# Semaphore sets by turns, spare matrix products, and attention operands in runs of eight

## The edit

Sixty semaphores are taken once, as two sets of thirty. A stage takes its semaphores from the set whose turn it is; at its start ScalarE clears and raises again those that the stage before used, outside of any block. The blocks of SyncE for raising and clearing are gone. A norm issues 11 products of 128 x 512 whose results nobody reads, once five chunks are centered; a router issues 5 before it waits for its loads. In the first attention the columns of the weights are reordered on the host, so that a token's row holds each component's eight pixels side by side, and each copy of q, k and v is split into one instruction per component that reads and writes runs of eight.

```diff
--- before.py
+++ after.py
@@ -81,7 +81,7 @@
 
 
     def __init__(self, env, name, stack):
-        self.nc, self.name, self.stack, self.blocks, self.taken = env.nc, name, stack, ExitStack(), []
+        self.env, self.nc, self.name, self.stack, self.blocks, self.taken = env, env.nc, name, stack, ExitStack(), 0
 
     def sb(self, n, shape, dt=F32):
         return self.stack.enter_context(self.nc.sbuf_tensor(f"{self.name}_{n}", shape, dt))
@@ -91,14 +91,17 @@
 
     def sems(self, names, suffix=""):
 
-        s = {n: self.stack.enter_context(self.nc.semaphore(f"{self.name}_{n}{suffix}")) for n in names.split()}
-        self.taken += s.values()
-        with self.nc.Block() as block:
-            @block.sync
-            def _(sp):
-                for sem in s.values():
-                    sp.sem_inc(sem, ONE)
-        return s
+        env = self.env
+        if not self.taken:
+
+            env.turn = 1 - env.turn
+            for sem in env.sets[1 - env.turn][0:env.used[1 - env.turn]]:
+                self.nc.scalar.sem_clear(sem)
+                self.nc.scalar.sem_inc(sem, ONE)
+        names = names.split()
+        first, self.taken = self.taken, self.taken + len(names)
+        env.used[env.turn] = self.taken
+        return {n: env.sets[env.turn][first + i] for i, n in enumerate(names)}
 
     def block(self):
         return self.nc.Block()
@@ -115,13 +118,36 @@
         st = Tools(env, name, stack)
         yield st
         st.blocks.close()
-        if st.taken:
-
-            with env.nc.Block() as block:
-                @block.sync
-                def _(sp):
-                    for sem in st.taken:
-                        sp.sem_clear(sem)
+
+
+SET = 30
+
+
+def first_sets(env):
+
+    nc = env.nc
+    env.sets = [[env.ctx.enter_context(nc.semaphore(f"set{k}_{i}")) for i in range(SET)] for k in range(2)]
+    env.turn, env.used = 0, [0, 0]
+    with nc.Block() as block:
+        @block.sync
+        def _(sp):
+            for sem in env.sets[0] + env.sets[1]:
+                sp.sem_inc(sem, ONE)
+
+
+def last_sets(env):
+
+    with env.nc.Block() as block:
+        @block.sync
+        def _(sp):
+            for sem in env.sets[0] + env.sets[1]:
+                sp.sem_clear(sem)
+
+
+def keep_busy(nc, env, ps, n):
+
+    for _ in range(n):
+        nc.tensor.matmul(ps, env.ident[:, :], env.X[:, 0:8, :].rearrange("p t c -> p (t c)"), start=True, stop=True)
 
 
 def norm_stage(env, name, eps, xT, renorm=False, std2_all=None, steps=None):
@@ -218,6 +244,9 @@
 
         @block.tensor
         def _(pe):
+            pe.wait_ge(s["centered"], ONE + 5)
+            keep_busy(nc, env, psT[1][:, 512:1024], 11)
+
             def chunk(i, k, first):
 
                 pe.wait_ge(s["normed"], ONE + i + 1)
@@ -776,13 +805,13 @@
                     a = 0 if r < 2 else H - K
                     sp.dma_start(raw_k[p, INNER:, :], image("k")[:, a:a + K, :]).then_inc(s["k_in"], 16)
 
-                sp.wait_ge(s["planar_q"], ONE + 1)
+                sp.wait_ge(s["planar_q"], ONE + LR)
                 for r in range(RB):
                     p = slice(r * IMG, (r + 1) * IMG)
                     a = INNER_START[r] - E
                     sp.dma_start(raw_va[p], image("v")[:, a:a + FIRST, :]).then_inc(s["va_in"], 16)
 
-                sp.wait_ge(s["planar_k"], ONE + 2)
+                sp.wait_ge(s["planar_k"], ONE + 2 * LR)
                 for r in range(RB):
                     p = slice(r * IMG, (r + 1) * IMG)
                     a = INNER_START[r] - E
@@ -840,14 +869,17 @@
                         exps(r + 1, 1 - parity)
 
                 act.wait_ge(s["k_in"], ONE + 8 * 16)
-                nc.scalar.activation(k[:, 0:SUB].rearrange("p r c x -> p r x c"), raw_k[:, 0:SUB].rearrange("p r (x c) -> p r x c", c=LR), ACT.Copy).then_inc(s["planar_k"], 1)
+                for c in range(LR):
+                    nc.scalar.activation(k[:, 0:SUB].rearrange("p r c (t x) -> p c r t x", x=8)[:, c], raw_k[:, 0:SUB].rearrange("p r (t c x) -> p c r t x", c=LR, x=8)[:, c], ACT.Copy).then_inc(s["planar_k"], 1)
                 act.wait_ge(s["va_in"], ONE + 4 * 16)
-                nc.scalar.activation(v[:, 0:FIRST].rearrange("p r c x -> p r x c"), raw_va.rearrange("p r (x c) -> p r x c", c=HD), ACT.Copy).then_inc(s["planar_va"], 1)
-                act.wait_ge(s["planar_va"], ONE + 1)
+                for c in range(HD):
+                    nc.scalar.activation(v[:, 0:FIRST].rearrange("p r c (t x) -> p c r t x", x=8)[:, c], raw_va.rearrange("p r (t c x) -> p c r t x", c=HD, x=8)[:, c], ACT.Copy).then_inc(s["planar_va"], 1)
+                act.wait_ge(s["planar_va"], ONE + HD)
                 for kr in range(K):
                     draw(0, 0, kr)
                 act.wait_ge(s["vb_in"], ONE + 8 * 16)
-                nc.scalar.activation(v[:, FIRST:].rearrange("p r c x -> p r x c"), raw_vb.rearrange("p r (x c) -> p r x c", c=HD), ACT.Copy).then_inc(s["planar_vb"], 1)
+                for c in range(HD):
+                    nc.scalar.activation(v[:, FIRST:].rearrange("p r c (t x) -> p c r t x", x=8)[:, c], raw_vb.rearrange("p r (t c x) -> p c r t x", c=HD, x=8)[:, c], ACT.Copy).then_inc(s["planar_vb"], 1)
                 exps(0, 0)
                 row(0, 0)
                 with act.Fori(0, 5) as m:
@@ -964,18 +996,19 @@
                     for j, b in cols:
                         nc.vector.tensor_tensor(table[:, t, 1, :, j], b, table[:, t, 0, :, j], ALU.subtract).then_inc(s["tabled"], 1)
                 dve.wait_ge(s["q_in"], ONE + 8 * 16)
-                nc.vector.tensor_scalar(q[:, :, :, :].rearrange("p r c x -> p r x c"), raw_q.rearrange("p r (x c) -> p r x c", c=LR),
-                                        SCALE, None, ALU.mult).then_inc(s["planar_q"], 1)
+                for c in range(LR):
+                    nc.vector.tensor_scalar(q[:, :, :, :].rearrange("p r c (t x) -> p c r t x", x=8)[:, c], raw_q.rearrange("p r (t c x) -> p c r t x", c=LR, x=8)[:, c], SCALE, None, ALU.mult).then_inc(s["planar_q"], 1)
                 dve.wait_ge(s["k_in"], ONE + 8 * 16)
-                nc.vector.tensor_copy(k[:, SUB:].rearrange("p r c x -> p r x c"), raw_k[:, SUB:].rearrange("p r (x c) -> p r x c", c=LR)).then_inc(s["planar_k"], 1)
-                dve.wait_ge(s["planar_q"], ONE + 1)
-                dve.wait_ge(s["planar_k"], ONE + 2)
+                for c in range(LR):
+                    nc.vector.tensor_copy(k[:, SUB:].rearrange("p r c (t x) -> p c r t x", x=8)[:, c], raw_k[:, SUB:].rearrange("p r (t c x) -> p c r t x", c=LR, x=8)[:, c]).then_inc(s["planar_k"], 1)
+                dve.wait_ge(s["planar_q"], ONE + LR)
+                dve.wait_ge(s["planar_k"], ONE + 2 * LR)
                 dve.wait_ge(s["tabled"], ONE + 1 + 3 * 6)
                 for kr in range(K):
                     scores(dve, 0, 0, 0, kr)
                 largest(dve, ch, 0, 0)
                 shift(dve, 0, 0)
-                dve.wait_ge(s["planar_vb"], ONE + 1)
+                dve.wait_ge(s["planar_vb"], ONE + HD)
                 row(0, 0)
                 with dve.Fori(0, 5) as m:
                     for odd in range(2):
@@ -1212,6 +1245,7 @@
 
             @block.tensor
             def _(pe):
+                keep_busy(nc, env, ps[:, 0:512], 5)
                 pe.wait_ge(s["loaded"], ONE + n_loads * 16)
                 for h, (a, b) in enumerate(parts):
                     for g in range(a, b):
@@ -2985,10 +3020,12 @@
         env.blanked = ctx.enter_context(nc.semaphore("blanked"))
         env.spared = ctx.enter_context(nc.semaphore("spared"))
         env.put = [ctx.enter_context(nc.semaphore(f"put{b}")) for b in range(2)]
+        first_sets(env)
         setup_stage(env)
         for name in stages or STAGES:
             STAGES[name](env)
         store_stage(env, out)
+        last_sets(env)
 
 
 def lstm_layer(env):
@@ -3042,6 +3079,10 @@
         for e in range(NE):
             full[[h * NE + e, LOW + h * NE + e], h, e] = 1.0
     out["full_select"] = full
+    for n, c in (("q", LR), ("k", LR), ("v", HD)):
+        for name in ("L0_conv_W" + n, "L0_conv_b" + n):
+            w = out[name]
+            out[name] = np.ascontiguousarray(w.reshape(w.shape[:-1] + (8, c)).swapaxes(-1, -2).reshape(w.shape))
     out["centre"] = np.kron(np.eye(2), np.eye(C) - 1.0 / C).astype(np.float32)
     out["gelu_ln_gT"] = np.ascontiguousarray(out.pop("L3_ffn_ln_g").T)
     out["gelu_ln_bT"] = np.ascontiguousarray(out.pop("L3_ffn_ln_b").T)
```

## The computation

```python
def _ln_c(v, eps=1e-06):
    m = jnp.mean(v, axis=-1, keepdims=True)
    s = jnp.var(v, axis=-1, keepdims=True)
    return (v - m) / jnp.sqrt(s + eps)

def _L0_conv_ref(x, Wq, bq, Wk, bk, Wv, bv, rpb, Wp, bp):
    ...
    q = (x @ Wq + bq).reshape(B, nh, H, W, lr) * scale
    k = (x @ Wk + bk).reshape(B, nh, H, W, lr)
    v = (x @ Wv + bv).reshape(B, nh, H, W, hd)
    ...
    k_win = k[:, :, idx_h][:, :, :, :, idx_w]
    v_win = v[:, :, idx_h][:, :, :, :, idx_w]
    attn = jnp.einsum('bhijc,bhikjlc->bhijkl', q, k_win)
    ...
    attn = jax.nn.softmax(attn.reshape(B, nh, H, W, K * K), axis=-1)
    ...
x = x + _L0_conv_ref(_ln_c(x), ...)
```

## Where the time went without the edit

| what | before |
|---|---|
| median of 3 runs | 4008.72 us |
| profiled execution | 4015.16 us, span 4013.4 us |
| PE busy | 2787.5 us (69%) |
| DVE busy | 2342.5 us (58%) |
| ACT busy | 1334.7 us (33%) |
| mean granted TensorE clock | 0.843 of full speed |

### Profiler output for the unedited kernel

How to read it: one execution, slowest core, us unless ns; L and a number is a source line. 1 busy time by engine, 2 the same in 40 slices (tenths; PEclk the granted TensorE clock), 3 DMA queues, 4 the chain that set the end, 5 groups by cost and what they waited for, 6 DMA issues and landing times. The chain is left out here.

```text
span 4013.4 us, 52965 instructions
## 1 busy us (share of the span) xinstructions
PE 2787.5 (69%) x16925; PEld 1455.4 (36%) x16926; DVE 2342.5 (58%) x2776; ACT 1334.7 (33%) x1818; POOL 573.3 (14%) x767
## 2 busy tenths in 40 slices
PE   3299999999937644000999992789846385498997
PEld 2145454454426523000333330566622344222222
DVE  4698888888644645400666665577763714455554
ACT  2311111111024322000555552455633201377775
POOL 0000000000000002776455552100000100000000
PEclk9599999999969975555999996799968696699998
DMA  4600000000020009301000002000000000100001
GB/s 79 131 3 2 5 5 2 5 5 3 5 38 0 0 15 71 77 26 40 24 28 28 29 27 73 12 0 0 0 8 0 14 0 1 27 0 0 0 0 32
DMA packets 157660, 81.66 MB, mean 20 GB/s; under 512 B 126242, under 2 KB 147284, under 8 KB 156436
## 3 DMA queue, kind: packets, MB, share of 16 engines
q1 hardware_dynamic: 144148, 66.79, 8.8%
q0 software_dynamic: 13440, 13.99, 1.1%
HBM read 45.90 MB, written 34.84 MB: 20 GB/s over the span
## 5 line engine op out<-in xcount | busy, mean ns | idle before, releaser
L887 PE MATMUL na_psO<-xT,ident 128*128 128x448 f32 x1470 | 611.8, 573 | 63.9 <-DVE xT L697 63.9
L1899 DVE SCALAR_TENSOR_TENSOR gated_hid<-gated_psL,gated_undo,gated_sl 128x512 f32<-128x512 f32 x280 | 209.9, 750 | 413.1 <-ACT gated_sl L1857 407.4
L887 PEld LDWEIGHTS na_psO<-xT,ident 128*128 128x128 f32 x1470 | 294.8, 203 | 358.8 <-issue 267.2
L2926 DVE TENSOR_TENSOR gelu_hid<-gelu_gate,gelu_act 128x896 f32<-128x896 f32 x224 | 244.0, 1092 | 224.3 <-PE gelu_psY L2836 120.9
L693 DVE TENSOR_TENSOR xT<-na_sc,na_v 128x2800 f32<-128x2800 f32 x105 | 322.5, 3071 | 49.5 <-PE na_psO L887 39.6
L2894 ACT ACTIVATE gelu_act<-gelu_psU,gelu_b,gelu_undo 128x896 f32<-128x896 f32 x224 | 245.1, 1097 | 105.1 <-PE gelu_psU L2853 104.9
L1857 ACT ACTIVATE gated_sl<-gated_psU,gated_undo 128x512 f32<-128x512 f32 x280 | 192.4, 687 | 238.3 <-PE gated_psL L1781 238.3
L1731 POOL DMA_INDIRECT gated_y_rows<-gated_yr,gated_to x224 | 215.7, 963 | 214.8 <-DVE gated_yr L1889 161.7
L815 ACT ACTIVATE na_sc<-na_psS 128x392 f32<-128x392 f32 x105 | 52.1, 497 | 579.8 <-PE na_psS L875 579.8
L1781 PE MATMUL gated_psU<-gated_xs,gated_w 128*128 128x512 f16 x672 | 203.7, 385 | 34.1 <-DVE gated_hid L1899 33.3
L1529 POOL DMA_INDIRECT gated_sorted_x<-gated_in_rows,gated_in_seat x196 | 209.2, 1067 | 117.4 <-issue 62.2
(11 more groups left out here) (505 smaller groups left out, 4746.4 us busy)
## 6 DMA issues: line engine op xcount, KB each, us to landing
gated_sorted_x<-gated_in_blank SPq DMA_DIRECT2D x1, 7392.0 KB, 25.0
gated_xr<-gated_sorted_x SPq DMA_DIRECT2D x56, 132.0 KB, 2.1
gated_out_y<-gated_y_rows SPq DMA_DIRECT2D x14, 448.0 KB, 4.7
gated_y_rows<-gated_yr,gated_to POOLq DMA_INDIRECT x224, 2.1
na_rows_o<-na_turned SPq DMA_DIRECT2D x60, 56.0 KB
na_rows_v<-na_qkv_rows SPq DMA_DIRECT2D x14, 224.0 KB, 3.2
xT<-na_rows_v SPq DMA_DIRECT2D x8, 392.0 KB, 15.5
gated_sorted_x<-gated_in_rows,gated_in_seat POOLq DMA_INDIRECT x196, 2.2
```

The lines of the kernel that those rows point to most:

```text
L887: last = nc.tensor.matmul(psO[parity][:, 0:HD * W], env.ident[:, :], ring[b][:, l].rearrange("p c j -> p (c j)"), start=(kr == 0 and l == ...
L1899: nc.vector.scalar_tensor_tensor(hid[k][j][:, :], psL[j % 2][:, :], undo3[:, :], sl[j % 2][:, :], ALU.mult, ALU.mult).then_inc(s["prod"], 1)
L2926: nc.vector.tensor_tensor(hid[k % 2][:, :, :], gate[(t * NE + e) % 2][:, :, :], act_out[k % 2][:, :, :], ALU.mult).then_inc(s["prod"], 1)
```

## Timing with the edit

Faster: a run takes 1.7% less time than it did.

The changed kernel takes 3943.27 us, the median of 4 runs from 3936.23 to 3946.46, against 4010.01 us for the kernel before in the same comparison. The ratio is 0.9832, 95% interval 0.9815 to 0.9849, so 66.7 us are gone. It is the fastest of the four, and the profiled one of before (4015.16 us) was longer than any of the four runs before, so the two traces differ by 79.2 us, 12 us more than the medians.

What follows compares the result with a forecast made beforehand. Every stage sits between barriers of all engines, so what lengthens a boundary lengthens the kernel. Boundaries 48, attention's head 10, norms 7 and routers 2 sum to 67 us off 4008.7, say 3943 us, range 3922 to 3968.

Steps and rivals of the forecast that it cites:

- The boundaries between stages: All-engine barriers with SyncE's clears and increments at some 32 boundaries: 52 us removed, net 48 us.
- the split: Of the 52 us at the boundaries, 1 us each for two barriers over some 32, and 20 us for clears and increments.
- The 0.06 us for one: Cost per further clear on SyncE, read from VectorE's idle time before the sign norm and the lstm norm.
- The returned part: Sixty increments at the kernel's start and sixty clears at its end give back about 4 us.
- ScalarE's new work: At stage starts ScalarE clears and refills the old set while others work; it is seldom wanted first.
- The feared case: ScalarE's clears and increments delay each stage's first ScalarE work, spare products still run: 4025 us; chance of slower 0.03.
- The attention's head: Two ScalarE copies into v, in runs of eight, fall to 6.5 and 7.5 us; with k about 10 us.
- The spare products: TensorE at its upper clock for the transposes: 7 us in seven norms, 1 us in each of two routers.
- If the clock lasts over the gap: Condition in the norms, on the gap behind the spare products: up to 2 us each, half taken, 7 us.

## Looking back

### Why the prediction was right

**The sum.** 3943 us were predicted and 3943.3 measured, with 67 and 66.7 us taken off. The direction and the order of the terms were right, but the match to a microsecond is luck: 4008.7 less 67 is 3941.7 and was rounded to 3943, the boundaries were put 5 us too high and the rest about 9 us too low, and the three parts, each made alone, add up to 70.6 us and not 66.7. In the traces of all three parts the attention's rows were shorter too, by 3 to 9 us that no term of the forecast names (last paragraph here).

**The boundaries between stages are the main cause.** The forecast was 52 us removed and 4 returned, 48 net. With the two sets of semaphores alone the kernel took 3964.9 instead of 4007.8 us, 43.0 us off; the idle stretches between 24 pairs of neighbouring stages fell from 55.7 to 13.0 us, and with three more around the gated experts from 81.1 to 32.8, by 48.3 us. What the forecast had wrong is the split: it gave 1 us to the two barriers of each boundary (32 us) and 20 us to the clears and increments. With the two barriers put back into the changed kernel only 17 us came back in the medians (21 by the ratios), and the 24 stretches grew by 17.3 us, 0.33 us a barrier; the other 25.5 us of these stretches were the clears and increments that SyncE did in single file. The 0.06 us for one, read off two idle times of 1.9 and 1.5 us, was good: in the trace of before they stand 56 to 59 ns apart, and 324 clears and 324 increments at this price are some 37 us by themselves. The step that failed was to put 1 us on the barriers by guess and 20 us on the rest, where the counts and that price would have given the rest. The two errors cancelled, which is luck too: 52 us were forecast as removed, and some 51 us were found (48.3 in the 27 stretches and 1.5 at each end).

**The returned part.** 4 us were forecast for the sixty increments at the start and sixty clears at the end. The first norm starts 2.1 us later, and the stretch behind the last expert stage is 1.6 us longer: 3.7 us. Both are net of a boundary that got 1.5 us shorter. The sixty increments alone moved the first load from 1.2 to 4.5 us, and from the end of the store to the end of the kernel it is now 13.1 us instead of 9.9: 6.5 us in all, before the 3 us that those two boundaries gave. So the term was put too low, and the count of 3.7 us fits it only because the two boundaries are counted with it.

**ScalarE's new work.** It was said to be hidden, and with the sets alone the head, the norms and the routers each kept their length in sum within 0.5 us. The feared case of over 3 us a stage did not come: the 323 clears of 41 ns, each with its increment, follow one another 98 to 99 ns apart, at most 27 at the start of one stage (2.6 us), and run while the other engines have begun.

**The attention's head.** 10 us were forecast, of which most by two copies of v at 6.5 and 7.5 us. They took 5.33 and 6.07 us instead of 10.14 and 11.83, and with the runs of eight alone the head shortened by 11.1 us, the kernel by 14.7. The mechanism is the one named: TensorE and VectorE waited for ScalarE to finish these copies. Before, the second copy ended at 188.7 us, ScalarE's exponentials of the first row stood right behind it until 192.5, and VectorE, idle for 8.4 us, started its first weighing at 192.6. Only the size of a copy was off. The plain copy's price (0.92 us for 896 elements) gives 5.5 and 6.4 us for 5376 and 6272 elements; the forecast stood 1 us above that for each, without a row for it, and eight calls turned out to cost no such extra. What of the 14.7 us goes beyond the head is not settled: in the same trace the attention's rows were 9.0 us shorter. The Trainium skill, SBUF — State Buffer, in its note on SBUF cachelines, says that lines are of 16 bytes and that each access that crosses to a new line pays. The trace agrees in direction: with steps of 224 bytes on the written side 5376 elements took 1.89 ns each, in runs of 32 bytes 0.99 ns, calls included.

**The spare products.** 7 us in seven norms and 1 us in each of two routers were forecast, 9 in sum; alone they took 12.9 us off. In that trace the norms and routers lost 11.1 us and the attention's rows 3.1 us. The terms were mis-sized both ways. The routers gave 6.7 us in the trace: 98 passes need 21.1 us when TensorE comes to them idle and 17.3 us when it comes warm, and VectorE waits for exactly these. The norms gave 4.4 us. "If the clock lasts over the gap" was the right condition and decided norm by norm. In the changed kernel five norms have no gap and their transposes run at 109 to 118 ns from the first on (222 ns before), but the products overrun, and in all five the first transpose starts 0.4 to 1.0 us late behind them. The first norm has a gap of 3.8 us and gained nothing (38.87 against 38.88 us). The last one has a gap of 2.5 us, and its first fourteen weight loads took 2.85 us. With 15 products instead of 11 in the first norm and 13 in the last, the gaps were 0.7 and 0.4 us, the granted clock stayed at 1.00, and the norms took 37.34 and 35.57 us, against 38.87 and 36.47. That it is the gap and not the greater number of products is shown by the last norm of the kernel with the barriers put back: 11 products again, but a gap of 1.4 us, and 35.57 us. The Trainium skill, TensorE: Matmul & The Clock Gate, section "What's actually happening", puts it that "the default state is throttled, and activity releases the throttle"; the trace agrees, with 0.54 granted after the 3.7 us gap and 1.00 after the short one.

**What was not foreseen and stays open.** In all six profiles with some part of the change, the early rows of the attention are 3 to 9 us shorter in sum than in the two profiles of before, at a granted clock of 0.97 to 1.00 instead of 0.94. The changed kernel has 4.1 us of it. With the sets alone it was 7.4 us, with the spare products alone 3.1, with the runs of eight alone 9.0. All parts move the moment at which TensorE comes to the loop, but no run isolated this. Nor is it shown that the change does it at all: both profiles of before are of executions (4015.2 and 4012.0 us) above the median of 4007.8 us of eleven runs that reach from 3998.7 to 4015.2, with a mean granted clock from 0.843 to 0.849, so a faster execution of the kernel before may have such rows too. The windowed attention's 5 us, on the other hand, are no part of the change: the kernel before, profiled again, had it at 418.8 us too, and the other kernels had it anywhere from 418.0 to 424.9 us.

### What to carry to other kernels

Count the semaphore instructions that stand alone between two barriers: at some 0.06 us each, in single file with all engines waiting, they were worth more than the barriers themselves (26 to 31 us against 12 to 17 in the 24 stretches here), and any engine that is idle at the start of a stage can do them behind the barrier. Spare products help only if the real ones follow at once; their number has to be set stage by stage, since a gap of 3.8 us lost all of the gain and an overrun returns part. Even then it is not exact: the same 22 passes took from 11.3 to 12.8 us, as a varying number of the first ones ran at the lower clock. Where a copy changes the layout, a reordering of the weights on the host can buy runs of contiguous elements on both sides for nothing.

### What the runs showed of the hardware

An otherwise empty block, which is a barrier of all engines, cost 0.33 us, and a clear or an increment on SyncE 0.056 to 0.059 us. A ScalarE copy of 128 x 5376 f32 in SBUF went from 10.14 to 5.33 us by a change of order alone, eight calls instead of one. The granted clock of TensorE stood at 1.00 in the transposes after 15 us of products and a gap of 0.7 us, and averaged 0.54 after 12 us of products and a gap of 3.7 us. With the same 11 products in another norm, a gap of 1.4 us kept transposes at 109 ns and one of 2.5 us let them start at 213 ns. And one kernel's windowed attention took 423.9 us in one execution and 418.8 in another, so a difference of 5 us in one stage between two single profiles is no evidence by itself.
